# Attention stage of a four-layer graph kernel: second-layer transposes between the two graphs' scores

## The diff under test

Where the next visit is of the second layer, its transposes are issued after the first graph's score and before the second's. Where it is of the first layer, they stay ahead of both. The wait on `pj_taken` now stands in both calls of `scores`, and the signal that scores are done follows the second graph's alone.

```diff
-            def scores(p, v):
+            def scores(p, v, graphs):
                 after(pe, um_ready, v)
                 pe.wait_ge(pj_taken, JOBS * v + KC)
-                for b in range(GB):
+                for b in graphs:
                     i = split_product(
                         pe, us[:, b], [h_hi[p][:, c, b] for c in range(KC)], [h_lo[p][:, c, b] for c in range(KC)],
                         [g_hi[:, c, :, b] for c in range(KC)], [g_lo[:, c, :, b] for c in range(KC)])
-                i.then_inc(us_ready, 1)
+                if graphs[-1] == GB - 1:
+                    i.then_inc(us_ready, 1)
...
                 project(3, it, l, p, v)
-                if has_next:
+                if has_next and nl == 0:
                     open_visit(ni, nl, np_, v + 1)
-                scores(p, v)
+                scores(p, v, (0,))
+                if has_next and nl == 1:
+                    open_visit(ni, nl, np_, v + 1)
+                scores(p, v, (1,))
                 project(KC + 1, it, l, p, v)
```

## What the kernel has to compute

```python
for l in range(2):
    m_left  = einsum('bsh,oh->bso', h, W_left[l])
    m_right = einsum('bsh,oh->bso', h, W_right[l])
    u_left  = einsum('bih,bjh->bij', h, m_left) / temper
    u_right = einsum('bih,bjh->bij', h, m_right) / temper
    u = u_left * adj_tri + u_left * diag_mask + u_right * swapaxes(adj_tri, 1, 2)
    delta = exp(u) * adj
    attention = delta / (sum(delta, axis=2) + 1e-10)
    ctx = attention @ (einsum('bsh,oh->bso', h, W_lin[l]) + b_lin[l])
    h = relu(layer_norm(ctx) * ln_a[l] + ln_b[l])
x = layernorm(x + h)
```

## Where the time went without the edit

| what | value |
|---|---|
| median of three runs | 2919.23 us |
| the profiled execution's own time | 2920.86 us |
| its span in the trace | 2919.2 us |
| TensorE (PE) busy over the span | 2844.0 us, 97% |
| TensorE busy between 60 and 860 us of the span | 792.03 us |
| VectorE (DVE) busy | 2401.5 us, 82% |
| ScalarE (ACT) busy | 1921.1 us, 66% |
| GpSimd (POOL) busy | 1473.3 us, 50% |

### Its profile

The page is one execution under the profiler, slowest core; times in us unless marked ns, Lnnn a source line. Parts: engine busy times, 40 slices in busy tenths (PEclk is TensorE's granted clock), DMA queues, the critical chain, the costliest instruction groups (busy, mean ns, idle before and its releaser), DMA issues. The chain is left out here.

```text
span 2919.2 us, 67508 instructions
## 1 busy us (share of the span) xinstructions
PE 2844.0 (97%) x21632; PEld 2751.5 (94%) x21632; DVE 2401.5 (82%) x5897; ACT 1921.1 (66%) x4968; POOL 1473.3 (50%) x1446
## 2 busy tenths in 40 slices
PE   8999999999998999999999997999999998999997
PEld 7999999999998999999999997989899897999997
DVE  5887888888887888888888887888888886999998
ACT  4444454454455677676676675888888886777775
POOL 1323323323324554554554554565665654777776
PEclk9999999999999999999999998999999999999998
DMA  6111011011011011011011011211111111122211
GB/s 180 33 43 43 29 43 43 29 49 37 29 57 58 28 38 36 27 38 36 27 38 36 27 37 31 71 38 50 39 49 50 38 50 45 60 63 75 63 63 58
DMA packets 124413, 137.39 MB, mean 47 GB/s; under 512 B 8128, under 2 KB 124352, under 8 KB 124352
## 3 DMA queue, kind: packets, MB, share of 16 engines
q1 hardware_dynamic: 124352, 136.62, 15.0%
HBM read 82.06 MB, written 54.53 MB: 47 GB/s over the span
## 5 line engine op out<-in xcount | busy, mean ns | idle before, releaser
L296 PE MATMUL g_pj<-w_hi,g_h_hi 128*128 128x384 f32 x2112 | 730.1, 346 | 6.0 <-DVE g_h_lo L1267 2.9
L296 PE MATMUL g_pj<-w_hi,g_h_lo 128*128 128x384 f32 x2112 | 712.0, 337 | 0.0
L296 PE MATMUL g_pj<-w_lo,g_h_hi 128*128 128x384 f32 x2112 | 482.6, 337 | 0.0
L296 PEld LDWEIGHTS g_pj<-w_hi,g_h_hi 128*128 128x128 f32 x2112 | 398.7, 189 | 10.9 <-DVE g_v_lo L1290 3.7
L296 PEld LDWEIGHTS g_pj<-w_hi,g_h_lo 128*128 128x128 f32 x2112 | 399.2, 189 | 0.0
L296 PEld LDWEIGHTS g_pj<-w_lo,g_h_hi 128*128 128x128 f32 x2112 | 377.8, 188 | 0.0
L1752 ACT ACTIVATE mh_e_s<-mh_a_s,mh_nb 128x128 f32<-128x128 f32 x768 | 297.0, 394 | 1.5 <-DVE mh_nb L1846 1.3
L1061 POOL TENSOR_TENSOR g_own<-g_vself,g_bself 128x384 f32<-128x384 f32 x192 | 191.9, 1011 | 205.4 <-ACT g_bself L1139 149.6
L1675 POOL TENSOR_TENSOR mh_e_s<-mh_e_s,mh_rd 128x512 f32<-128x512 f32 x192 | 195.5, 1046 | 119.6 <-DVE mh_rd L1863 119.6
L1133 ACT ACTIVATE g_v_hi<-g_pj 128x384 fp32r<-128x384 f32 x384 | 180.5, 483 | 90.1 <-PE g_pj L296 90.1
L476 POOL TENSOR_TENSOR g_sd<-g_vs,half_c 128x2 f32<-128x2 f32 x63 | 43.8, 695 | 349.5 <-DVE g_vs L668 349.5
(11 more groups left out here) (213 smaller groups left out, 8631.0 us busy)
## 6 DMA issues: line engine op xcount, KB each, us to landing
x<-o SPq DMA_DIRECT2D x96, 384.0 KB, 2.8
xin<-x SPq DMA_DIRECT2D x96, 384.0 KB, 3.4
xin<-in_x SPq DMA_DIRECT2D x32, 384.0 KB, 3.4
out_x<-o SPq DMA_DIRECT2D x32, 384.0 KB, 2.8
adjin<-in_adj SPq DMA_DIRECT2D x64, 128.0 KB, 3.0
adjin<-adj_t SPq DMA_DIRECT2D x64, 128.0 KB, 3.1
adj_t<-g_adj_t SPq DMA_DIRECT2D x32, 128.0 KB, 2.2
raw<-in_L_gnn_W_left SPq DMA_DIRECT2D x3, 576.0 KB, 6.4
```

What stands on the lines that cost most here:

```text
L296: last = pe.matmul(out, a, b, start=(first and i == 0), stop=(close and i == len(products) - 1))
```

## Expected

TensorE was taken to bound the first stage; 32 visits of 0.60 us add 19 us, up to 22 us with the scores' restart at 0.68, giving 2939 us, range 2931 to 2948.

## On the chip

Run time went up by 0.81%.

The changed kernel takes 2943.65 us (median of four runs, 2942.22 to 2943.96) against 2919.39 us (median of four runs too): a ratio of 1.0081 with a 95% interval of 1.0068 to 1.0093. It is 24.3 us slower. The profiled execution's own time is 2943.85 us.

A forecast was written before the change was run, and what follows sets the result against it.

The forecast's parts named there:

- The score starts as late as in the old order, and the transposes come on top: First graph's score on TensorE: starts near 421.79 against 421.81 us, with the transposes after it; a visit grows about 0.60 us.
- The second restart of the scores, up to 0.08 us: Second graph's score on TensorE: its first pair takes 0.20 us, later ones 0.12, adding up to 0.08 us a visit.
- The next visit's first projection just finds ScalarE's rounded copy of its input, and a small wait could add a few us: At the visit's end: copy ends near 426.1 us, projection due near 426.25; a small wait could add a few us.
- The main term: First stage, TensorE's visits followed by a second-layer visit: 32 x 0.60 = 19 us lost.
- VectorE's chain is anchored in TensorE's own earlier work, so a delay is not caught up in the next visit: First stage, between visits: VectorE's work follows TensorE's earlier work, so each visit's growth of about 0.60 us stays.
- TensorE is busy 792.03 of 800 us: First stage, 60 to 860 us: TensorE bounds it; most idle time is 7.3 us ahead of second-layer transposes.
- the forecast's strongest rival: First graph's score: low part ready when projections end, score fills the 0.24 us gap; gain 7 us, 2912 us; faster 0.04.

## Review

### Why the prediction was right

**The main cause.** The six transposes had been covering TensorE's wait for VectorE's third low part (the remainder of the third joint projection, which the scores read), and the change moved them behind the instruction that waits. With the change TensorE stood still for 0.62 us ahead of the first graph's score in each of the 32 visits that are followed by a second-layer visit. When that score was made to wait for the low part only ahead of its last three matmuls, and nothing else was touched, the changed kernel went from 2943.65 to 2922.12 us, level with the kernel before (2921.46 us, measured beside it; ratio 1.0002, 0.9992 to 1.0012). The same later wait in the old order made no difference (2921.05 us). A second way of closing the gap, VectorE making the third low part ahead of the normalised rows, left 2934.04 us; by the traces it saved 19.8 us at the gap and lost 9.2 at another stage.

One visit that is followed by a second-layer visit, in us between the starts of its parts on TensorE (the means over such visits, 13.55, 14.24 and 13.52, agree):

| part | before | changed | changed, later wait |
|---|---|---|---|
| context of the visit before, two joint projections | 5.30 | 5.29 | 5.28 |
| first value projection, and the gap behind it | 1.70 | 2.20 | 1.59 |
| transposes | 0.61 | 0.58 | 0.58 |
| scores of the two graphs | 2.23 | 1.17 + 1.16 | 1.07 + 1.14 |
| second value projection | 1.59 | 1.60 | 1.62 |
| next visit's first joint projection | 2.14 | 2.24 | 2.24 |
| sum | 13.57 | 14.24 | 13.52 |

**The score starts as late as in the old order, and the transposes come on top.** This step was right in kind. The first graph's score started 2.31 us after the first value projection's start before the change (419.50 to 421.81) and 2.20 us after (428.81 to 431.01). The forecast took 0.14 us from the low part's end to the score, by the delay of the transposes behind their own release; the score needed 0.06 us. So the time from the value projection to the work behind it grew by 0.50 us and not by the forecast's 0.60.

**The second restart of the scores, up to 0.08 us.** The forecast expected that each of the two scores, no longer one behind the other, begins with one longer step. It came: the two scores together took 2.33 us instead of 2.23, and the second one alone 1.16 us where one that follows the other without a break takes 1.08.

**The next visit's first projection just finds ScalarE's rounded copy of its input, and a small wait could add a few us.** It was a wait: the projection took 0.10 us more by the table, some 3 us in 32 visits, and the weight-load queue lost 5.1 us to it in 28 visits. The forecast named this and left it out of its sum.

**The sum.** Forecast: 32 visits of 0.60 us, 19 us, up to 22 with the restart; 2939 us within 2931 to 2948. Measured: 0.67 us a visit by the table, 32 x 0.67 = 21 us, and 22.0 us by the stage's end; the medians differ by 24.3 us. The main term was 0.10 us too large, the wait for the rounded copy (0.10 us) was left out and the restart (0.10 us) was counted in part, so the errors nearly cancelled. That the sum came so close is in part luck.

**VectorE's chain is anchored in TensorE's own earlier work, so a delay is not caught up in the next visit.** Right: VectorE began the third low part 1.47 us after the start of the first value projection before the change (419.50 to 420.97) and 1.46 us after it (428.81 to 430.27), so it came later with TensorE. Visits followed by a first-layer one took 13.63 us in both kernels, and the loss added up from visit to visit.

**A misread row.** "TensorE is busy 792.03 of 800 us" and the 0.24 us of idle time ahead of the transposes are figures of the weight loads. The matmul row of the kernel before is 800.00 of 800, and by the matmuls' starts the gap ahead of the transposes was 0.11 us (1.70 against 1.59 us for the value projection). The conclusion that TensorE bounds the stage stands, but the forecast's strongest rival, a gain of 7 us where the low part is ready when the projections end and the score fills that gap, was priced with the wrong row: 32 x 0.11 us are 3.5. The changed order with the later wait shows what filling the gap was worth: the value projection and its gap took 0.11 us less than in the kernel before, the next visit's first projection, by the wait for the rounded copy, 0.10 us more, and the time was that of before. The Trainium skill, Trainium Kernel Development and Optimization, section Best Practices, says to judge how far TensorE is from its limit by its FLOP utilisation and by how busy its weight loads are, and not by matmul busy time. The trace agrees: in the same 800 us weight loads were busy 792.03 us before and 772.15 us after, 19.9 us less, and matmuls 12.7 us less; 0.67 us in 28 to 29 visits are 19 us.

### What to carry to other kernels

Before moving work away from in front of an instruction that waits, look at when each of that instruction's own releases comes: work that itself has a small wait (0.11 us here) may be covering a larger one (0.62 us here). Where the late operand feeds only the last matmuls of a product, put the wait ahead of those; that made the order of transposes and score indifferent here. A reordering on a second engine can close a gap on the first and still lose half of it elsewhere, so look at every stage that the moved result starts.

### What the runs showed that was not expected

VectorE's addition of two operands in SBUF, ahead of the exponentials, took 0.79 instead of 0.42 us when it was issued while GpSimd's tensor operation ran, and ended 0.28 us after that one. With the low part made ahead of the normalised rows this happened in 31 visits, each time with the end 0.28 to 0.29 us behind GpSimd's, and the visits followed by a first-layer one took about 0.3 us longer. The Trainium skill, SBUF — State Buffer, section SBUF: two separate sides, says that a VectorE operation with two SBUF inputs and a GpSimd operation that reads SBUF take a shared port by turns, so that the later one waits for the earlier one's end. The trace agrees: the addition, issued at 415.37 us, ended only after GpSimd's operation had ended at 415.88 us.

TensorE started a score 0.06 us after VectorE's low part was done, while transposes started 0.14 us after the rows that released them; why the two differ no run here shows.
